# A per-token sum moved from a matmul into the bias of an exponential, masks ahead of the scores, and moved SBUF offsets

## The edit

In the mixer `exponents` no longer issues the matmul with `unpick`; a new small table `ncum_s` holds the negated running sums per token, and `exponential` passes them as ScalarE's bias, one activation per head. In attention the mask matmuls come first, three per turn, one of them two blocks wide, and the products add to them; they start once all exponentials of the turn before are done. Small tables and padding are moved so that the large SBUF tiles begin at one offset.

```diff
@@ attention
-        rowmax, negmax = s.sb("rowmax", [P, 2, ST]), s.sb("negmax", [P, 2, ST])
-        rowsum, rowinv = s.sb("rowsum", [P, 2, ST]), s.sb("rowinv", [P, 2, ST])
+        rowmax, negmax, rowsum, rowinv = (keep["rows"][:, n].rearrange("p (a t) -> p a t", a=2) for n in range(4))
...
+        DIAGONALS = [(384, 1), (256, 2), (128, 1)]
...
-                        for m, t in enumerate(ROW_ORDER):
+                        pe.wait_ge(exp_done, ST * (NQ * x.load + NQ + n))
+                        for bk, (at, blocks) in enumerate(DIAGONALS):
+
+                            pe.matmul(score[bk][:, at:at + blocks * P].rearrange("p (n t) -> p n t", n=blocks),
+                                      ident16[:], mask16[:].unsqueeze(1).to_broadcast([P, blocks, P]), start=True,
+                                      stop=False, skip_group_check=True)
+                        for t in ROW_ORDER:
                             bk, at = S_AT[t]
-
-                            freed = {0: 1, 1: 3, 2: 4}[bk]
-                            if t != 0:
-                                pe.wait_ge(exp_done, ST * (NQ * x.load + NQ + n - 1) + freed)
                             w = (t + 1) * P
                             product(pe, score[bk][:, at:at + w], q_hi[:, idx, t * P:(t + 1) * P],
-                                    q_lo[:, idx, t * P:(t + 1) * P], k_hi[:, b, 0:w], k_lo[:, b, 0:w], True, False)
-                            pe.matmul(score[bk][:, at + t * P:at + w], ident16[:], mask16[:],
-                                      start=False, stop=True).then_inc(score_full, 1)
+                                    q_lo[:, idx, t * P:(t + 1) * P], k_hi[:, b, 0:w], k_lo[:, b, 0:w], False, True,
+                                    skip_group_check=True).then_inc(score_full, 1)
@@ mixer
                 def exponential(n):
                     w.need("d_full", n + 1)
-                    act.activation(A[n % 2][:], A[n % 2][:], ACT.Exp).then_inc(q["e_done"], 1)
+                    c, h0 = n // QUADS, 4 * (n % QUADS)
+                    for h in range(4):
+                        rows = A[n % 2][:, h * P:(h + 1) * P]
+                        mm = act.activation(rows, rows, ACT.Exp, bias=ncum_s[:, c, h0 + h:h0 + h + 1])
+                    mm.then_inc(q["e_done"], 1)
...
                     pe.matmul(bank, ident16[:], future16[:].unsqueeze(1).to_broadcast([P, 4, P]), start=True,
                               stop=False)
-                    pe.matmul(bank, parts[:, toks(c)], unpick[:, h0:h0 + 4].unsqueeze(2).to_broadcast([96, 4, P]),
-                              start=False, stop=False)
                     for h in range(4):
                         mm = pe.matmul(bank[:, h], pick[:, h0 + h, :], parts[:, toks(c)], start=False, stop=h == 3)
...
+                w.gone("e_done")
+                dve.tensor_scalar(ncum_s[:], cum_s[:, :, 0, :], -1.0, None, ALU.mult).then_inc(q["ncum"], 1)
@@ program
             "half": s.sb("half", [P, TT]),
+            "to_512": s.sb("to_512", [P, 56]),
...
+            keep["mask16"], keep["rows"] = r.sb("mask16", [P, P], BF16), r.sb("rows", [P, 4, 2 * ST])
+            r.sb("to_512", [P, 32])
             keep["cos"], keep["sin"] = r.sb("cos", [P, SEQ]), r.sb("sin", [P, SEQ])
-            keep["mask16"] = r.sb("mask16", [P, P], BF16)
...
             keep["future16"] = m.sb("future16", [P, P], BF16)
+            m.sb("to_512", [P, 104])
...
-    nc = bacc.Bacc("TRN2", target_bir_lowering=False, num_devices=1)
+    nc = bacc.Bacc("TRN2", target_bir_lowering=False, num_devices=1, dynamic_dma_scratch_size=2048)
```

More of the change, by code:

```diff
@@ L86, in block, with product @@
         return self.stack.enter_context(self.nc.Block())
[L89 to L93, removed]
+def product(pe, out, w_hi, w_lo, x_hi, x_lo, first, last, **kw):
+    pe.matmul(out, w_lo, x_hi, start=first, stop=False, **kw)
+    pe.matmul(out, w_hi, x_lo, start=False, stop=False, **kw)
+    return pe.matmul(out, w_hi, x_hi, start=False, stop=last, **kw)
 def load_inputs(nc, x, cos, sin, w_qkv, keep):
@@ L771, in _ @@
             dve.tensor_copy(keep["pick"][:], one_hot[:]).then_inc(cast, 1)
-            dve.tensor_scalar(keep["unpick"][:], one_hot[:, :, 0], -1.0, None, ALU.mult).then_inc(cast, 1)
 def mixer(nc, keep, w_mix):
     resid, xT_hi, xT_lo, ident, ident16 = (keep[n] for n in ("resid", "xT_hi", "xT_lo", "ident", "ident16"))
-    half_pow, pick, unpick, future16, ones = (keep[n] for n in ("half", "pick", "unpick", "future16", "ones"))
+    half_pow, pick, future16, ones = (keep[n] for n in ("half", "pick", "future16", "ones"))
     NC = ST
@@ L801, in mixer @@
         o_hi, o_lo = s.sb("o_hi", [P, MT, HID], F32R), s.sb("o_lo", [P, MT, HID], F32R)
-        conv_s, norm_s = s.sb("conv_s", [P, CONVS, 5]), s.sb("norm_s", [P, MT])
         acc, act_x = s.sb("acc", [P, 2, SEQ]), s.sb("act_x", [P, 2, SEQ])
@@ L806, in mixer @@
         gateT = s.sb("gateT", [P, MT, SEQ])
-        cum_s, dt_s, total_s = s.sb("cum_s", [P, NC, 6, GH]), s.sb("dt_s", [P, NC, GH]), s.sb("total_s", [P, NC, GH])
-        rest_s, grow_s, chunk_s, late_s = (s.sb(n, [P, NC, GH]) for n in ("rest_s", "grow_s", "chunk_s", "late_s"))
-        skip_s = s.sb("skip_s", [P, GH])
         parts = s.sb("parts", [96, SEQ], BF16)
@@ L821, in mixer @@
         square, square_sum = s.sb("square", [P, MT // 2, P]), s.sb("square_sum", [P, 2, P])
+        cum_s, dt_s, total_s = s.sb("cum_s", [P, NC, 6, GH]), s.sb("dt_s", [P, NC, GH]), s.sb("total_s", [P, NC, GH])
+        rest_s, grow_s, chunk_s, late_s = (s.sb(n, [P, NC, GH]) for n in ("rest_s", "grow_s", "chunk_s", "late_s"))
+        skip_s, ncum_s = s.sb("skip_s", [P, GH]), s.sb("ncum_s", [P, NC, GH])
+        conv_s, norm_s = s.sb("conv_s", [P, CONVS, 5]), s.sb("norm_s", [P, MT])
         mean_square, rstd = s.sb("mean_square", [P, 1]), s.sb("rstd", [P, 1])
@@ L848, in mixer @@
         PER = dict(tile=NPROJ, w_hi=NPROJ, w_lo=NPROJ, tap0=CONVS, taps=3 * CONVS, silu=CONVS,
-                   gate=MT, turned=MT + 1, kept=MT + 1, tab=4, cumT=1, part=4, remain=2, gap=2, exps=3, late=1,
+                   gate=MT, turned=MT + 1, kept=MT + 1, tab=4, cumT=1, part=4, remain=2, gap=2, exps=3, late=1, ncum=1,
                    cb_full=NC, cb_done=NC, d_full=NC * QUADS, e_done=NC * QUADS, m_done=NC * QUADS,
@@ L1170, in step @@
                 act.activation(rest_s[:], rest_s[:], ACT.Exp).then_inc(q["exps"], 1)
+                w.need("ncum", 1)
                 exponential(0)
@@ L1590, in last_stage @@
                 add_out(w, 0)
-            steps(dve, "tab group_tab taps remain gap late x_dt x_late m_done from_done y_done s_done u_done sq_sum "
+            steps(dve, "tab ncum group_tab taps remain gap late x_dt x_late m_done from_done y_done s_done u_done sq_sum "
                        "mean o_lo out_done", step, last_stage)
@@ L1792, in program @@
                 keep[name] = m.sb(name, [P, CHUNKS, MH])
+            keep["pick"] = m.sb("pick", [96, MH // GROUPS, P], BF16)
             keep["conv"] = m.sb("conv", [P, GROUPS * (2 + GW // P), 5])
@@ L1795, in program @@
             keep["skip"], keep["ones"] = m.sb("skip", [P, MH]), m.sb("ones", [P, 2])
-            keep["pick"] = m.sb("pick", [96, MH // GROUPS, P], BF16)
-            keep["unpick"] = m.sb("unpick", [96, MH // GROUPS], BF16)
             keep["future16"] = m.sb("future16", [P, P], BF16)
+            m.sb("to_512", [P, 104])
             mixer_tables(nc, keep, *(a[n] for n in ("w_dt", "dt_bias", "a_log", "conv", "norm", "d_skip")))
```

## What the kernel has to compute

```python
# attention, 32 heads of 128
scores = jnp.einsum('bhtd,bhsd->bhts', q, k) * (1.0 / np.sqrt(HD))
scores = jnp.where(mask, scores, -jnp.inf)
att = jax.nn.softmax(scores, axis=-1)
...
# mixer, 128 heads of 64
cum = jnp.cumsum(dA.reshape(b, nc, CS, H), axis=2)
Ldec = jnp.exp(cum[:, :, :, None, :] - cum[:, :, None, :, :])
Ldec = jnp.where(mask[None, None, :, :, None], Ldec, 0.0)
scores = jnp.einsum('bcihn,bcjhn->bcijh', Cc, Bc) * Ldec * dtc[:, :, None, :, :]
y_intra = jnp.einsum('bcijh,bcjhp->bcihp', scores, xc)
```

## The kernel as it stood

| | before |
|---|---|
| time, median of 3 (lowest to highest) | 3487.85 us (3486.13 to 3488.79) |
| the profiled execution: time, span | 3479.68 us, 3478.0 us |
| busy of the span: TensorE, VectorE, ScalarE, GpSimd | 93%, 56%, 45%, 38% |
| attention, 20 to 880 us of the span: TensorE busy, granted clock | 814.74 us, 0.99 |
| mixer, 1130 to 3180 us: TensorE busy, granted clock | 1936.40 us, 0.96 |
| mixer: ScalarE busy, VectorE busy, GpSimd busy | 947.75, 1206.14, 892.73 us |

### Its profile

How to read it: one execution, slowest core, us unless ns; L and a number is a source line. 1 busy time by engine, 2 the same in 40 slices (tenths; PEclk the granted TensorE clock), 3 DMA queues, 4 the chain that set the end, 5 groups by cost and what they waited for, 6 DMA issues and landing times. The chain is left out here.

```text
span 3478.0 us, 52555 instructions
## 1 busy us (share of the span) xinstructions
PE 3222.4 (93%) x16700; PEld 2558.2 (74%) x16700; DVE 1962.9 (56%) x3062; ACT 1548.0 (45%) x3028; POOL 1330.4 (38%) x940
## 2 busy tenths in 40 slices
PE   6999999999797799999999999989989999999798
PEld 5878787787676567767767767767767767767586
DVE  5566666566442365575466465565565575566441
ACT  3566555555221535435534535435435435534220
POOL 3343433342122344344344344444344344344221
PEclk9999999999898899999999989999999999999899
DMA  1000000000110211211111201211211201211011
GB/s 61 31 30 30 27 21 12 30 30 1 42 50 13 67 32 43 62 31 43 62 32 42 62 28 46 58 33 44 59 33 43 62 31 43 65 30 36 31 47 45
DMA packets 66555, 138.29 MB, mean 40 GB/s; under 512 B 7008, under 2 KB 8416, under 8 KB 65312
## 3 DMA queue, kind: packets, MB, share of 16 engines
q1 hardware_dynamic: 66336, 135.53, 12.7%
HBM read 133.41 MB, written 2.10 MB: 39 GB/s over the span
## 5 line engine op out<-in xcount | busy, mean ns | idle before, releaser
L993 POOL TENSOR_TENSOR mx_w_lo<-mx_raw,mx_w_hi 128x512 fp32r<-128x512 f32 x288 | 371.3, 1292 | 434.2 <-ACT mx_w_hi L1064 434.2
L981 POOL TENSOR_TENSOR mx_u_lo<-mx_u,mx_u_hi 128x512 fp32r<-128x512 f32 x130 | 173.6, 1337 | 384.4 <-ACT mx_u_hi L1049 384.4
L1311 PE MATMUL mx_Y<-mx_x_dt,mx_pairs 128*128 128x64 f32 x2048 | 285.3, 285 | 8.2 <-DVE mx_pairs L1463 8.2
L1049 ACT ACTIVATE mx_u_hi<-mx_u 128x512 fp32r<-128x512 f32 x130 | 82.0, 631 | 439.9 <-DVE mx_u L1399 439.9
L1311 PEld LDWEIGHTS mx_Y<-mx_x_dt,mx_pairs 128*128 128x128 f32 x2048 | 263.8, 201 | 11.0 <-DVE mx_pairs L1463 10.4
L1006 POOL TENSOR_TENSOR mx_skip_x<-mx_x_tok,mx_skip_s 128x1024 f32<-128x1024 f32 x64 | 149.1, 2330 | 296.5 <-DVE mx_y L1482 198.3
L365 POOL TENSOR_TENSOR at_by_cos<-at_by_cos,at_by_sin 128x512 f32<-128x512 f32 x80 | 103.2, 1290 | 366.3 <-DVE at_by_sin L507 366.3
L91 PE MATMUL mx_O<-mx_o_hi,mx_u_lo 128*128 128x512 f32 x520 | 223.0, 429 | 21.3 <-DVE mx_mean_square L1411 21.3
L1429 DVE SCALAR_TENSOR_TENSOR mx_acc<-mx_A,mx_conv_s,mx_acc 128x511 f32<-128x511 f32 (+2 forms) x192 | 143.5, 747 | 148.5 <-ACT mx_acc L1083 144.0
L1064 ACT ACTIVATE mx_w_hi<-mx_raw 128x512 fp32r<-128x512 f32 x288 | 178.4, 625 | 105.5 <-DMA mx_raw<-in_w_mix 104.7
L1429 DVE SCALAR_TENSOR_TENSOR mx_acc<-mx_Y,mx_conv_s,mx_acc 128x511 f32<-128x511 f32 (+2 forms) x192 | 143.6, 748 | 130.1 <-ACT mx_acc L1083 125.6
(11 more groups left out here) (228 smaller groups left out, 9154.9 us busy)
## 6 DMA issues: line engine op xcount, KB each, us to landing
mx_raw<-in_w_mix SPq DMA_DIRECT2D x352, 256.0 KB, 2.6
rope_stage<-in_w_qkv SPq DMA_DIRECT2D x8, 1536.0 KB, 6.3
f_raw<-in_L_gu SPq DMA_DIRECT2D x20, 512.0 KB, 3.2
rope_stage<-in_w_o SPq DMA_DIRECT2D x8, 1024.0 KB, 5.4
f_d_raw<-in_L_d SPq DMA_DIRECT2D x20, 256.0 KB, 3.0
keep_resid<-in_x SPq DMA_DIRECT2D x1, 2048.0 KB, 8.5
out<-keep_resid SPq DMA_DIRECT2D x1, 2048.0 KB, 7.4
f_raw<-in_L_gu_tail SPq DMA_DIRECT2D x2, 384.0 KB, 3.5
```

What stands on the lines that cost most here:

```text
L981: pool.tensor_tensor(u_lo[:, m], u[:, m], u_hi[:, m].bitcast(F32), ALU.subtract)\
L993: pool.tensor_tensor(w_lo[:, n % WS], raw[:, load_no(w.b, "w", n) % 2], w_hi[:, n % WS].bitcast(F32), ALU.subtract).then_inc(q["w_lo"], 1)
L1311: mm = pe.matmul(Y[k // 2][:, at:at + HW], pairs[:, n % PS, h], x_dt[:, col:col + HW], start=True, stop=True)
```

## Timing with the edit

Change in run time: -1.5%.

| | before | after |
|---|---|---|
| time, median of 4 | 3487.52 us (3486.13 to 3488.79) | 3432.27 us (3431.36 to 3442.55) |
| ratio | | 0.9848 (0.9829 to 0.9867) |
| the profiled execution's span | 3478.0 us | 3431.0 us |
| mean granted TensorE clock of the span | 0.964 | 0.956 |
| TensorE, VectorE, ScalarE, GpSimd busy | 93%, 56%, 45%, 38% | 92%, 57%, 49%, 39% |

The account below looks back on a forecast made before the run. The prediction took TensorE to bound the kernel where the change acts. It took 19 us for the mixer and 11 us for the attention masks off 3487.85 us, giving 3458 us, range 3425 to 3485.

Parts of the forecast that it names:

- The moved offsets count as nothing: SBUF offsets of the large tiles: moving them was counted as worth nothing.
- The mixer gains 19 us from the removed matmul: Mixer: without the subtracting matmul (ceiling 56 us), middle chunks gain 21 us, first chunks 6, last chunks lose 8; together 19.
- the exponentials reach VectorE: Mixer, ScalarE: four exponentials of 128 columns replace one of 512, so each quad reaches VectorE about 0.5 us later.
- the wait in a last chunk: Mixer, 16 last chunks: TensorE already waits 0.51 us for VectorE's product, which comes 0.5 us later; 8 us lost.
- a middle chunk: Mixer, 24 middle chunks: there is slack, and 0.88 us each is kept, 21 us.
- The strongest way to a slower kernel: Mixer: exponentials do not overlap, bias costs 0.09 us each, late quads stall TensorE 0.85 us; 3525 us; slower: 0.10.
- The masks save some 0.25 us a turn, 11 us in all: Attention: three masks in a row change type once, saving 0.25 us per turn, 16 us over 64 turns, 11 counted.
- TensorE need not wait for the exponentials of the turn before: Attention: the wait for all exponentials is already met, since the transposes ahead need them; no size given.
- The sum, 3458 us with 3425 to 3485: Whole kernel: 3487.85 - 19 - 11 = 3458 us, range 3425 to 3485; faster by over 0.2%: 0.79.

## Review

### Why the kernel became faster, and where the prediction was right and wrong

The main cause of the 55 us is the part of the change that looks like housekeeping. With the moved SBUF offsets alone the kernel before took 3448.17 instead of 3493.55 us, 45 us less; some 29 us of that are the matmuls' pace, the other 16 a higher granted clock. Matmuls of 512 columns whose stationary and moving operand lie in areas that begin at the same offset start every 0.227 us; with different offsets it was 0.231 to 0.235 us. When the kernel after was given back an offset between xT and the weights it lost 18 us by its ratio to the kernel before, 26 us by its time, and the matmuls between those two slowed down from 389 to 395 ns; the output products of the mixer and of the feed-forward network, whose operands still shared an offset, did not. The masks ahead of the scores add 9 to 13 us by the traces. The bias, which gives the change its name, costs 6 us: 3432.16 us with it and 3426.13 us without, all else equal.

- *The moved offsets count as nothing.* This step failed: a term was put at nothing without a reason, and it is the largest of all, 45 us. The trace of before held the hint: output products of the feed-forward network, whose operands shared an offset, had a median of 389 ns, projections out of xT 394 to 399 ns, at equal shape.
- *The mixer gains 19 us from the removed matmul.* The step failed; it is a loss of 6 us. The prediction added up what each chunk keeps of the removed matmul's 0.22 us a quad, against exponentials that end later. Its pieces were sized rightly: the exponentials reach VectorE 0.53 us later per quad (0.5 was said), the wait in a last chunk grew from 0.51 to 1.46 us (TensorE arrives 0.44 us earlier, two matmuls of 0.22 us, and the product comes 0.53 us later), and a middle chunk of the second sequence became shorter, 15.98 us against 16.69 us in the kernel with moved offsets and masks but no bias (0.71 us; 0.88 was said). The removed matmuls' 56 us less the 32 us by which TensorE's waits grew are 24 us, near the 19 that were said. What was missing is a term for TensorE's clock. Longer waits are followed by more stretches at the lower clock: behind the wait of 0.51 us the clock fell in 4 of the 16 last chunks of the kernel without the bias (in 8 of the kernel before), behind 1.46 us in all 16, where the output product then ran at 0.63 instead of 0.39 us a matmul. Over the kernel the bias lowered the mean granted clock from 0.964 to 0.956, 28 us, and lengthened the waits by 32 us; 56 us of matmuls pay for less than that.
- *The strongest way to a slower kernel is the longer exponentials.* It was told as a stall of 0.85 us for each of the two late quads of every chunk, 3525 us. That did not come. But even with the matmul removed and no longer exponential in exchange (the subtraction left out) the kernel took 3415.90 us, 10 us less than with the matmul instead of 56: of the 56 us, 23 went into longer waits of TensorE and 24 into a lower clock.
- *The masks save some 0.25 us a turn, 11 us in all.* This step holds by the traces: 9 us alone, 13 us on top of the offsets. A turn now pays once for the change from the bf16 masks to the products (0.31 us for the product behind the masks, where 0.23 is normal). The times of the kernel with the masks alone say 14 to 36 us; that difference is not explained. That TensorE need not wait for the exponentials of the turn before holds too: no wait for them shows ahead of the masks.
- *The sum, 3458 us with 3425 to 3485.* The measured 3432.27 us lies in the range, by luck in good part: two errors of opposite sign met, 45 us too little for the offsets and 25 us too much for the bias. The reason given for a faster kernel, the removed matmul, is not why it is faster.

That the lower clock follows from the waits is read from the rows behind them in three kernels; no run held the waits and changed the clock alone. Why a matmul starts later when its operands lie at different offsets is not shown either, only that it does in these kernels.

### What to carry to other kernels

Compare the start-to-start distance of matmuls of the same shape across the kernel; where it differs by a few per cent, look at the SBUF offsets of both operands, and test padding by itself. Work taken off a busy engine is worth what is left after its next waits grow: read the slack of the chain that it waits for, and, for TensorE, look whether the matmuls behind a wait run at the lower clock. A change of several parts should be timed part by part: here one part paid for another that loses.

### What the runs showed of the hardware

In these kernels a matmul of 512 columns with operands at one offset started every 0.227 us, and with operands at different ones every 0.235 us, in stretches where VectorE, ScalarE and GpSimd did little or nothing; the medians over the whole trace with different offsets are 0.231 to 0.234 us. The Trainium skill, "SBUF — State Buffer", section "Who interferes with whom", gives TensorE two independent read ports, one for the moving operand and one for weights, shared with no other engine. It names no cost of where the two operands lie to each other; the measurement shows one.

An exponential of 128 columns with a bias from a table takes 352 ns on average, and eight in a row 2.13 us, so each further one adds 0.25 us and overlaps the one before by about 0.1 us. The Trainium skill, "ScalarE: Activation LUTs", section "What ACT_TABLE_LOAD costs", states an overlap of about 93 ns; the trace agrees with its 0.1 us. Its formula for a bias by pointer, 280 ns + 0.833 ns a column, gives an estimate of 387 ns for one; the trace has 352.
